# Turned row split ahead of the residual and statistics in two graph blocks

### What does this kernel compute?

```python
# 0: two attention layers
scores = Wh @ Ws.T;  a = softmax(scores) * adj;  out = leaky_relu(a @ Wh + x)
# 1: graph convolution
A_ = A + eye;  H = relu((A_ * d_inv_sqrt[:, None] * d_inv_sqrt[None, :]) @ H_in @ W)
# 2: mean of neighbours
out = relu((adj / deg) @ h @ W_neigh.T + b_neigh + h @ W_self.T + b_self)
# 3: two products with adj
h = relu(adj @ (x @ W1) + b1);  out = adj @ (h @ W2) + b2
```

### What was edited?

In VectorE's slot of blocks 1 and 2, `rows_lo` of tile pp is issued ahead of `residual` of tile p instead of behind it. No other engine's program changes, and no instruction is added or taken away.

```diff
                         p, pp = before(b, u), before(b, u, 2)
                         if ep:
                             total(*p)
-                        if ep:
-                            residual(*p)
                         if fin:
                             rows_lo(*pp)
                         if ep:
+                            residual(*p)
                             norm(*p)
                         if fin:
                             self_term(*pp)
```

### Where does the old version spend its time?

How to read it: one execution, slowest core, us unless ns; L and a number is a source line. 1 busy time by engine, 2 the same in 40 slices (tenths; PEclk the granted TensorE clock), 3 DMA queues, 4 the chain that set the end, 5 groups by cost and what they waited for, 6 DMA issues and landing times.

```text
span 746.1 us, 13241 instructions
## 1 busy us (share of the span) xinstructions
PE 719.9 (96%) x3984; PEld 611.2 (82%) x3984; DVE 481.4 (65%) x1111; ACT 338.8 (45%) x785; POOL 324.6 (44%) x346
## 2 busy tenths in 40 slices
PE   8999999999999999999999999999979998899996
PEld 7888888888888888888888888887757777679985
DVE  3867777777776656566566566555666657775466
ACT  5666665656666463556546547522222412221112
POOL 1057676767766315553644544456562000003200
PEclk9999999999999999999999999999999999999999
DMA  7133324242331301822323323376652211110012
GB/s 267 36 135 118 137 85 169 85 148 105 114 139 57 127 0 65 205 72 92 120 70 99 112 70 118 67 142 147 154 136 64 89 59 58 58 42 3 1 44 73
DMA packets 63139, 72.39 MB, mean 97 GB/s; under 512 B 36336, under 2 KB 56432, under 8 KB 58992
## 3 DMA queue, kind: packets, MB, share of 16 engines
q1 hardware_dynamic: 63088, 71.78, 31.0%
HBM read 46.60 MB, written 16.78 MB: 85 GB/s over the span
## 4 chain that ended last, share of the span: by engine, by line
PE 86%; DVE 8%; issue 2%; ACT 2%; POOL 1%; DMA 0%; SPq 0%; DVEq 0%; ACTq 0%; POOLq 0%
PE scores L1902 38%; PE ob L1902 26%; PE tb L1902 8%; PE tb L2071 7%; PE xb L1902 3%; DVE zb L1611 1%; DVE xt_l L1222 1%; DVE zb L1678 1%; DVE zb L1614 1%; DVE norm_values L1684 1%; PE tb L2015 1%; DMA xres<-features_scratch 0%; PE xb L2096 0%; PE tb L1921 0%; PE xb L1950 0%
## 5 line engine op out<-in xcount | busy, mean ns | idle before, releaser
L671 POOL TENSOR_TENSOR prob<-prob,arow 128x512 f32<-128x512 f32 x128 | 191.9, 1521 | 146.4 <-ACT prob L875 146.4
L1902 PE MATMUL ob<-val,stationary 128*128 128x512 f32 x960 | 186.7, 344 | 0.0
L1902 PEld LDWEIGHTS ob<-val,stationary 128*128 128x128 f32 x960 | 146.7, 189 | 18.4
L1222 DVE TENSOR_TENSOR stationary<-tb,stationary 128x512 fp32r<-128x512 f32 x128 | 85.5, 688 | 57.2 <-ACT stationary L776 56.1
L1902 PE MATMUL scores<-wst_h,whs_h 128*128 128x512 f32 x256 | 102.6, 401 | 0.0
L1902 PE MATMUL scores<-wst_h,whs_l 128*128 128x512 f32 x256 | 100.0, 390 | 0.0
L1902 PE MATMUL scores<-wst_l,whs_h 128*128 128x512 f32 x256 | 99.8, 390 | 0.0
L1319 DVE TENSOR_REDUCE row_values<-scores 128x1 f32<-128x512 f32 x128 | 86.0, 683 | 13.5 <-PE scores L1902 12.0
L776 ACT ACTIVATE stationary<-tb 128x512 fp32r<-128x512 f32 x128 | 72.9, 595 | 42.4 <-PE tb L2071 40.9
L875 ACT ACTIVATE prob<-scores,row_values 128x512 f32<-128x512 f32 x128 | 86.8, 690 | 11.4 <-DVE row_values L1326 11.4
L2071 PE MATMUL tb<-ident,prob 128*128 128x128 f32 x512 | 71.7, 272 | 0.0
(11 more groups left out here) (227 smaller groups left out, 1203.2 us busy)
## 6 DMA issues: line engine op xcount, KB each, us to landing
arow<-in_adj SPq DMA_DIRECT2D x32, 1024.0 KB, 5.2
adjacency_halves<-arow SPq DMA_DIRECT2D x16, 512.0 KB, 3.0
features_scratch<-xs SPq DMA_DIRECT2D x32, 128.0 KB, 1.9
xres<-features_scratch SPq DMA_DIRECT2D x32, 128.0 KB, 2.1
keep<-in_x SPq DMA_DIRECT2D x4, 512.0 KB, 6.6
xres<-in_x SPq DMA_DIRECT2D x16, 128.0 KB, 2.1
self_term_scratch<-rst SPq DMA_DIRECT2D x16, 128.0 KB, 1.7
rin<-self_term_scratch SPq DMA_DIRECT2D x16, 128.0 KB, 2.1
```

The costliest lines, as they stand in the source:

```text
L671: nc.gpsimd.tensor_tensor(prob[u][:, cs], prob[u][:, cs], arow[u][:, cs], ALU.mult).then_inc(g.msk.sem, 1)
L1222: return nc.vector.tensor_tensor(dst, v, h.bitcast(F32), ALU.subtract)
L1902: return nc.tensor.matmul(o, l, r, start=start, stop=stop)
```

### How fast was the old version?

| | us |
|---|---|
| median of 3 runs | 748.05 (747.47 to 749.39) |
| the profiled execution's own time | 747.91 |
| its span | 746.1 |
| TensorE busy | 719.9 (96%) |
| VectorE busy | 481.4 (65%) |
| ScalarE busy | 338.8 (45%) |
| GpSimd busy | 324.6 (44%) |

### What was expected?

TensorE, busy 96% of the span, was taken as the bound, waiting for xt_l in blocks 1 and 2. Gains of 7.8 and 2.8 us, together 10.6, took 747.91 to 737.3, by the median 737.4; range 734.5 to 741.0.

### What happened to the run time?

Change in run time: -1.3%.

The changed kernel takes 738.5 us (median of 4 runs, 738.28 to 738.77) beside 748.15 for the kernel before: the ratio is 0.9866, with a 95% interval of 0.9853 to 0.9878. The forecast was 737.4 with a range of 734.5 to 741.0. The profiled execution took 738.67 us with a span of 736.9.

What follows compares the result with a forecast made beforehand.

Steps and rivals of the forecast that it cites:

- TensorE waits for xt_l, and the new order ends it: Blocks 1 and 2: recorded waits 7.8 and 5.9 us; block 1's were to fall to about 2 us.
- Block 2 becomes VectorE's slot of 3.90 us: Block 2: VectorE's slot replaces the 4.32 us ring as bound; 2.8 us gained of 7.0 waited.
- the eights: Projections 5 and 8, behind eight sum matmuls; in block 1 each was still to wait 0.56 us.
- twelves: Projections 6 and 9, behind twelve sum matmuls; in block 1 forecast at 4.42 us of TensorE work without a wait.
- step 7: From the start of projection 6 to that of 7; in block 1 a wait of 0.27 us was forecast.
- Block 1 gives 7.8 us: Block 1: 9.3 us of real waits less 1.7 new, plus 0.07 for each of some five projections, rounded down.
- Projection 0: First projection of block 1: its real wait for xt_l of 1.63 us was counted within the 9.3 us.
- the ring of 4.05: Block 1's cycle from projection to projection, projections 3 to 9: 5.33 us less 1.28 makes 4.05 us.
- I count nothing for it: Block 1: SyncE's late residual load priced at zero, with bounds of 0 and 1.0 us in each of two slots.
- The row's own path: Block 1, projections 4 and 7: turn, xt_h, xt_l to TensorE take 1.34 us against 1.07 of work, 0.27 each.
- In the new order independent instructions follow each other: VectorE's pipeline: xt_l may start before the sum's second half ends; without that overlap, block 2 gains 1 us less.
- Rival 2: Block 1: SyncE's turns, stores and loads become the ring, taking 1 us from about five slots: 742.4 us; chance 0.10.

Runs made afterwards that it cites:

- e1: The kernel before with the new order in block 1 alone, block 2 left as it was: 741.18 us, ratio 0.9902.
- e2: The kernel before with the new order in block 2 alone, block 1 left as it was: 746.15 us, ratio 0.9965.
- e5: The changed kernel, but VectorE's norm takes the reciprocal of the variance without waiting for ScalarE's square root: 737.14 us, ratio 0.9847.
- e10: The changed kernel with two rst buffers and, in block 2, low_part ahead of the norm's reciprocal and ScalarE keeping the projection before the deviation: 737.31 us, ratio 0.9849.
- e8: The changed kernel run once more without an edit: 738.11 us, ratio 0.9863.
- e4: The changed kernel with two buffers for rst, odd tiles using an idle one, each parity with its own semaphore: 738.24 us, ratio 0.9860.
- e3: The changed kernel, but GpSimd's self loop waits for the residual step instead of the sum: 742.09 us, ratio 0.9908.
- e9: As e10, but in block 2 rows_lo stands behind the residual step instead of ahead of it: 738.72 us, ratio 0.9863.
- e6: The changed kernel with both the later self loop of e3 and the two rst buffers of e4: 740.41 us, ratio 0.9898.
- e7: The changed kernel, but rows_lo stands behind the residual step and ahead of the statistics: 739.76 us, ratio 0.9878.

### Why was the prediction right, and where it was off?

1. *TensorE waits for xt_l, and the new order ends it*: right. The waits went from 13.7 to 2.4 us, and the blocks add up (e1, e2). The moved step stands in 13 slots of each block, not 14, so 26 `rows_lo` come ahead and not 28; no term of the sum used this.
2. *Block 2 becomes VectorE's slot of 3.90 us*: right, with keep as the new wait: VectorE's instructions xt_l stand 3.90 to 3.99 us apart, and taking the root out of the slot (e5) or filling it (e10) shortens the eights by 0.32. TensorE shows 3.90 in the eights alone. Its twelves take 4.26, as their row comes late (keep, 0.48), and step 7 makes that up with 3.63. The last projection of block 2 starts 9.71 us earlier and projection 15 of block 1 6.70; so block 2 gave 3.0 us, forecast 2.8.
3. *Block 1 gives 7.8 us*: mis-sized. Of the 6.70, 0.48 arose before block 1 began (its sums start at 502.98 instead of 503.46), so it gave 6.2. Two terms are behind it, and what stands outside them gave back 0.4: steps 1 to 3 and 10 to 15 are 0.9 us shorter together, where I had 0.5.
   - Projection 0 gave 0.83 instead of 1.63, counted from the start of the block's sums. e8 gave 1.51, e1 and e4 1.3. So the term was 0.1 to 0.3 too large and the rest is this one execution; what disturbed it, I can't say.
   - Projections 4 to 9. My terms make steps of 4.63, 4.05, 4.42, 4.69, 4.05 and 4.42, together 26.26; measured are 27.45, so 1.2 us are missing.
     - The twelves, 0.75 of the 1.2. Between 538.77 and 543.57 the projection took 1.50, four sums 1.17, the turn 0.19, eight sums 1.94. I had 1.49, 0.93, 0.13 and 1.86. The largest part, 0.24, is a row that came late: the profile marks no wait at the turn of 541.44, but xs is written only at 541.38, and four such matmuls took 0.93 in the earlier trace rows. The norm is late because the residual step takes 0.94. e3 bears this out: with the residual 0.52 shorter and the norm 0.36 longer its twelves take 4.64, 0.16 less.
     - The eights, 0.3. I had VectorE's load at 3.8 us, below the ring of 4.05. With 0.5 more for the residual VectorE's slot is 4.18 to 4.24 (e4, where it waits for no DMA) and itself the bound. The ring of 4.05 shows in e9 and e10: at step 8 the residual happened to take 0.41, beside casts of 2.70 us in all instead of 2.48, and the step took 4.06 and 4.03. The 4.07 of e3 doesn't show it, since there the longer norm fills VectorE's slot to 4.07.
     - Step 7, 0.2: 4.90 instead of 4.69. The landing of rst costs 0.06 to 0.40 here (e4, e8, e1). The "I count nothing for it" spoke of the load of xres alone; the landing of the store had no price in the sum.
   - The row's own path was put at 1.34 us; the rows that it names add up to 1.27, and at projection 4 of the changed kernel it took 1.31. That changes nothing here.
4. *"In the new order independent instructions follow each other"*: true for VectorE's own pipeline (xt_l 538.31, residual 538.64, starts 0.33 apart). What I didn't ask is which engine runs beside an instruction at its new place. The Trainium skill, SBUF — State Buffer, section "SBUF: two separate sides", says of the port pair that VectorE and GpSimd share that one engine holds it for a whole instruction and the other is blocked meanwhile. The traces agree: of residual and self loop the one that starts first keeps its length and the other's grows, 0.42 to 0.94 for the residual, 0.73 to 0.87 for the self loop in the kernel before. They fall short of a full block by some 0.13 us: waiting for the other's recorded end would give 0.65 + 0.42 = 1.07 and 0.28 + 0.73 = 1.01 (estimates from the rows at 538.56 and 540.40). Not every instruction lengthens: the statistics had 0.43 beside `widen`, and xt_l, which reads PSUM, 0.42 beside it in the kernel before (541.56).
5. *Rival 2, SyncE as block 1's ring*: it held in small. VectorE waits 1.04 us in two pieces for the landing of rst, at a price of 0.06 to 0.40, and 1.12 us for xres at no price that shows. e3 and e6 show how near it is: once the self loop waits for the step that waits for xres, it costs 3 to 4 us (e3).

The sum: 10.6 forecast, 9.2 in the profiled execution, of it 6.2 in block 1, 3.0 in block 2 and 0.5 before them, with 0.5 lost again behind the last projection. That these last two cancel is luck. By the medians it is 9.65, so the time came out 1.1 us above the forecast.

### What carries over to other kernels?

When a step is moved, look not only at who waits for it, but at what the other engines do at the times to which its neighbours shift: an instruction of VectorE and one of GpSimd on SBUF may have to be added, not laid beside each other. Once an order gets the ring down to one engine's slot, as in block 2, the place within the slot matters little (e7); only a shorter slot does (e5, e10). And an engine with slack should not be made to wait for a step that itself waits for a DMA: in e3 this tied GpSimd to the landing of xres, and with a turn of the adjacency ahead of the store in the same queue it made a wait of 3.3 us for the store's landing.

### What did the runs show that I had not expected?

VectorE's residual step: 0.42 us alone and 0.94 us beside GpSimd's 0.73 us instruction; the norm: 0.41 to 0.81 beside `widen`, by where it starts. A store of 128 KB that lands in about 3.3 us beside the turn of the adjacency, where the median over the kernel is 1.7. And a recorded wait of zero where 0.24 us were lost: TensorE's last matmul of 0.39 us counts as busy while the engine stands still, so lost time is read from the distance between starts.
